# The last feed-forward's down product with tokens on partitions

### Which function is being tuned?

```python
def _act_quant(x, bits=8):
    qb = float(2 ** (bits - 1) - 1)
    scale = qb / jnp.clip(jnp.max(jnp.abs(x), axis=-1, keepdims=True), EPS, None)
    x_dq = jnp.clip(jnp.round(x * scale), -qb, qb) / scale
...
def _weight_quant(w):
    s = jnp.clip(jnp.mean(jnp.abs(w)), EPS, None)
    w_dq = jnp.clip(jnp.round(w / s), -1.0, 1.0) * s
...
h = _bitlinear(hidden_states, w_up, bits)      # 512 -> 1024
h = jnp.square(jax.nn.relu(h))
out = _bitlinear(h, w_down, bits)              # 1024 -> 512
...
t = _to_tokens(x)
t = t + _L1_ffn_ref(_ln_t(t), L1_ffn_w_up, L1_ffn_w_down)
x = _from_tokens(t, x)
```

### Which lines change?

The down product runs in two halves of 96 tokens, each with tokens on partitions (8 matmuls of 512 columns into one PSUM tile `psd`). ScalarE scales a half by the token's factor on its way to SBUF (`od`), TensorE turns it back in four transposes into `psf`, and VectorE adds the residual from there and writes the output tile. The diagonals, the spreading matmuls and GpSimd's add are gone; the second half of a slab's output is turned and added in the next turn (`fourth`).

```diff
-        psd = ctx.enter_context(nc.psum_tensor("ff_d", [P, 2, 512], F32))
+        psd = ctx.enter_context(nc.psum_tensor("ff_d", [P, 512], F32))
+        psf = ctx.enter_context(nc.psum_tensor("ff_f", [P, 512], F32))
...
+        def slab_turns(eng, turn):
+            turn(-2, 0, -1, second=False, third=False, fourth=False)
+            turn(-1, 1, -1, third=False, fourth=False)
+            turn(0, 0, 0, fourth=False)
+            turn(1, 1, 0)
+            with eng.Fori(1, B // 2 - 1) as i:
+                turn(i * 2, 0, i)
+                turn(i * 2 + 1, 1, i)
+            turn(B - 2, 0, B // 2 - 1, first=False)
+            turn(B - 1, 1, B // 2 - 1, first=False, second=False)
+            turn(B, 0, B // 2, first=False, second=False, third=False)
...
-                def spread_factors(b):
...
-                def go_down(b):
-                    pe.wait_ge(factors_sb, ready(b))
-                    pe.wait_ge(q2_sb, ready(b * 2 + 1))
+                def go_down(b, h):
+                    n = b * 2 + h
+                    pe.wait_ge(q2_sb, ready(n))
+                    pe.wait_ge(scaled, free(n, 1))
+                    for c in range(UK):
+                        last = nc.tensor.matmul(psd[0:HALF, :], q2s[:, c, HALF * h:HALF * h + HALF], wdn[:, c, :],
+                                                start=(c == 0), stop=(c == UK - 1))
+                    last.then_inc(down_done, 1)
+
+                def turn_out(b, h):
+                    n = b * 2 + h
+                    pe.wait_ge(scaled, ready(n))
+                    pe.wait_ge(out_done, free(n, 1))
                     for k in range(NK):
...
+                        last = nc.tensor.transpose(psf[:, HALF * k:HALF * k + HALF], od[h][:, P * k:P * k + P],
+                                                   s.ident[0:HALF, 0:HALF])
+                    last.then_inc(back_turned, 1)
...
                     if second:
                         go_up(b + 1, 1 - q, 0)
+                    if fourth:
+                        turn_out(b - 1, 1)
                     if third:
                         turn_q2(b, q, 0)
                         turn_q2(b, q, 1)
-                        spread_factors(b)
                     if second:
                         go_up(b + 1, 1 - q, 1)
                     if third:
-                        go_down(b)
+                        go_down(b, 0)
+                        go_down(b, 1)
                     if first:
                         turn_q1(b + 2, q)
-
-                turns(pe, turn)
+                    if third:
+                        turn_out(b, 0)
...
-                def down_factors(b):
-                    dve.wait_ge(factors, free(b, 1))
-                    factor_step.begin(b)
-                    factor_step(V.tensor_scalar(f2[:, :], am2[:, :], s.wscale[0:HALF, 1:2], None, ALU.mult))
-                    for h in range(2):
-                        last = V.tensor_scalar(diag[:, h, :], s.ident[0:HALF, 0:HALF], f2[:, h:h + 1], None, ALU.mult)
-                    last.then_inc(diag_done, 1)
+                def down_factors(b, q):
+                    dve.wait_ge(scaled, free(2 * b + 1, 4))
+                    V.tensor_scalar(f2[q][:, :], am2[:, :], s.wscale[0:HALF, 1:2], None, ALU.mult).then_inc(factors, 1)
...
-                def product(b, q, i):
...
+                def residual(b, q, h, i):
+                    dve.wait_ge(back_turned, ready(b * 2 + h))
+                    if h == 0:
+                        dve.wait_ge(xr_in[q], dma_ready(i))
+                        dve.wait_ge(sent[q], dma_free(i))
+                    in_time = lambda t: t.rearrange("p k (t c) -> p k t c", c=C)
+                    V.tensor_tensor(yo[q][:, :, :].rearrange("p k (c t) -> p k t c", t=T)[:, :, TH * h:TH * h + TH, :],
+                                    in_time(psf[:, 0:NK * HALF].rearrange("p (k x) -> p k x", k=NK)),
+                                    in_time(xr[q][:, :, HALF * h:HALF * h + HALF]), ALU.add).then_inc(out_done, 1)
...
                     if third:
                         copy_q2(b, 1)
+                    if fourth:
+                        residual(b - 1, 1 - q, 1, i + q - 1)
...
-                    if third:
-                        product(b, q, i)
                     if first:
                         copy_q1(b + 2, q)
-
-                turns(dve, turn)
+                    if third:
+                        residual(b, q, 0, i)
...
-                        nc.gpsimd.tensor_tensor(yo[q][:, :, :].rearrange("p k (c t) -> p k t c", t=T),
-                                                in_time(ya[q]), in_time(xr[q]), ALU.add).then_inc(out_done, 1)
...
-                def copy_factors(b):
+                def scale_out(b, q, h):
+                    n = b * 2 + h
                     act.wait_ge(factors, ready(b))
-                    nc.scalar.activation(fb[:, :].rearrange("p (h x) -> p h x", h=2),
-                                         psd[:, :, 2 * CT:2 * CT + HALF], ACT.Copy).then_inc(factors_sb, 1)
...
+                    act.wait_ge(down_done, ready(n))
+                    act.wait_ge(back_turned, free(n, 2))
+                    nc.scalar.activation(od[h][:, :], psd[0:HALF, :], ACT.Identity,
+                                         scale=f2[q][:, h:h + 1]).then_inc(scaled, 1)
...
-                    if third:
-                        copy_factors(b)
                     if second:
                         relu(b + 1, other, 1)
                         scale_square(b + 1, other, 0)
                         square(b + 1, other, 1)
+                    if third:
+                        scale_out(b, q, 0)
                     if first:
                         round_q1(b + 2, q)
                     if second:
                         scale_square(b + 1, other, 1)
-
-                turns(act, turn)
+                    if third:
+                        scale_out(b, q, 1)
```

More of the change, by code:

```diff
@@ L1708, in feed_forward @@
     with ExitStack() as ctx:
-        (slab_in, xr_in, sent, raw_turned, stats_done, quant_done, square_steps, scale_step, var_done,
+        (slab_in, xr_in, sent, raw_turned, stats_done, quant_done, square_steps, var_done,
          rstd_done, shift_done,
          tn_done, q1f_done, q1_done, q1_turned, q1_sb, dq_done, up_done, relu_done, squared, sq_scaled, scale2_done,
-         q2_done, q2_turned, q2_sb, diag_done, factors, factors_sb, down_done, product_done, out_done) = s.sems(
+         q2_done, q2_turned, q2_sb, factors, down_done, scaled, back_turned, out_done) = s.sems(
             "ff",
-            "slab_in*2 xr_in*2 sent*2 raw_turned stats_done quant_done square_steps scale_step var_done "
+            "slab_in*2 xr_in*2 sent*2 raw_turned stats_done quant_done square_steps var_done "
             "rstd_done shift_done "
             "tn_done q1f_done q1_done q1_turned q1_sb dq_done up_done relu_done squared sq_scaled scale2_done "
-            "q2_done*2 q2_turned q2_sb diag_done factors factors_sb down_done product_done out_done")
+            "q2_done*2 q2_turned q2_sb factors down_done scaled back_turned out_done")
         def sb(name, shape, dt=F32):
@@ L1723, in pair @@
             return [sb(f"{name}{q}", shape, dt) for q in range(2)]
-        xa, xr, ya, yo = (pair(n, [P, NK, CT]) for n in ("xa", "xr", "ya", "yo"))
+        xa, xr, yo = (pair(n, [P, NK, CT]) for n in ("xa", "xr", "yo"))
         tn = pair("tn", [HALF, 2, N])
@@ L1733, in feed_forward @@
         am, sc, dq = pair("am", [HALF, 2]), sb("sc", [HALF, 2]), pair("dq", [HALF, 2])
-        am2, sc2, f2 = sb("am2", [HALF, 2]), sb("sc2", [HALF, 2]), sb("f2", [HALF, 2])
-        diag = sb("diag", [HALF, 2, HALF])
-        fb = sb("fb", [P, CT])
+        am2, sc2, f2 = sb("am2", [HALF, 2]), sb("sc2", [HALF, 2]), pair("f2", [HALF, 2])
+        od = pair("od", [HALF, N])
         s.bst, s.mv, s.dm = sb("bst", [P, 2, 6]), sb("mv", [P, 2, 2, 2]), sb("dm", [P, 2])
@@ L1760, in load_residual @@
                 def load_residual(b, q):
-                    sp.wait_ge(out_done, free(b, 2))
+                    sp.wait_ge(out_done, free(b * 2 + 1, 4))
                     sp.dma_start(xr[q][:, :, :], x_in[b]).then_inc(xr_in[q], 16)
                 def store(b, q):
-                    sp.wait_ge(out_done, ready(b))
+                    sp.wait_ge(out_done, ready(b * 2 + 1))
                     sp.dma_start(x_out[b], yo[q][:, :, :]).then_inc(sent[q], 16)
@@ L1784, in _ @@
             def _(pe):
-                for sem in (raw_turned, q1_turned, up_done, q2_turned, factors, down_done):
+                for sem in (raw_turned, q1_turned, up_done, q2_turned, back_turned, down_done):
                     pe.sem_inc(sem, LEAD)
@@ L1823, in turn_q2, with turn @@
                     last.then_inc(q2_turned, 1)
-                def spread_factors(b):
-                    pe.wait_ge(product_done, free(b, 1))
-                    pe.wait_ge(diag_done, ready(b))
-                    for h in range(2):
```

(58 more changed lines are left out.)

### Where does the old version spend its time?

One profiled execution on the slowest core, in us unless ns is written; L12 is line 12 of the kernel. 1 busy time (PEld: TensorE's weight loads), 2 busy tenths in 40 slices (PEclk: granted clock), 3 DMA queues, 4 the chain that ended last, 5 costly groups with the idle time before them and its releaser, 6 DMA issues. The chain is left out here.

```text
span 1861.1 us, 28248 instructions
## 1 busy us (share of the span) xinstructions
PE 1435.1 (77%) x8462; PEld 1179.6 (63%) x8462; DVE 1113.9 (60%) x2381; ACT 751.4 (40%) x1181; POOL 635.8 (34%) x918
## 2 busy tenths in 40 slices
PE   4578899999464289999999945497999994277676
PEld 4467788887343278888888834395888883155554
DVE  4622488888465654444445335313788886688886
ACT  2412455555242033333333224222555552177775
POOL 1100065556310446555555421000455565011111
PEclk7778899999697579999999965697999997588988
DMA  6423012221374046556555377343122121112221
GB/s 200 144 82 88 9 60 76 68 68 60 113 229 150 12 121 124 108 97 130 122 120 110 38 200 221 99 113 124 44 76 68 59 76 51 43 51 83 94 76 60
DMA packets 95966, 179.95 MB, mean 97 GB/s; under 512 B 13937, under 2 KB 31905, under 8 KB 95909
## 3 DMA queue, kind: packets, MB, share of 16 engines
q1 hardware_dynamic: 71828, 135.52, 23.1%
q0 software_dynamic: 16384, 31.51, 9.8%
q10 hardware_dynamic: 7696, 12.22, 2.1%
HBM read 113.12 MB, written 66.10 MB: 96 GB/s over the span
## 5 line engine op out<-in xcount | busy, mean ns | idle before, releaser
L731 PE MATMUL g_y<-L_z,L_pt 128*128 128x192 f32 x1024 | 197.5, 337 | 1.5 <-ACT L_pt L944 0.5
L889 POOL TENSOR_TENSOR L_xr<-L_xr,L_lnb 128x192 f32<-128x192 f32 x128 | 106.3, 859 | 208.1 <-DMA L_xr<-x 112.2
L731 PEld LDWEIGHTS g_y<-L_z,L_pt 128*128 128x128 f32 x1024 | 167.4, 194 | 6.8 <-ACT L_pt L944 6.8
L1269 POOL DMA_INDIRECT sums<-x_yo,x_places x64 | 103.0, 1609 | 136.4 <-ACT x_yo L1472 126.3
L936 ACT ACTIVATE L_e<-g_s,L_nm 128x512 f32<-128x512 f32 x128 | 88.0, 687 | 79.2 <-DVE L_nm L777 78.2
L699 PE MATMUL g_z<-L_kw,L_xnT 96*128 96x192 f32 x512 | 97.0, 344 | 26.1 <-DVE L_v L807 26.1
L699 PEld LDWEIGHTS g_z<-L_kw,L_xnT 96*128 96x128 f32 x512 | 87.1, 198 | 38.2 <-DVE L_v L807 38.2
L1381 DVE TENSOR_TENSOR x_mid<-ex_g,x_sig 128x480 f32<-128x480 f32 (+1 forms) x48 | 31.3, 653 | 132.8 <-ACT x_sig L1463 125.5
L896 POOL TENSOR_TENSOR L_t<-L_rstd 128x48 f32<-128x48 f32 x96 | 29.2, 305 | 224.5 <-DVE L_rstd L831 219.5
L777 DVE TENSOR_REDUCE L_nm<-g_s 128x1 f32<-128x512 f32 x128 | 87.5, 684 | 27.6 <-PE g_s L708 26.8
L786 DVE SCALAR_TENSOR_TENSOR L_p<-L_e,L_rl,L_adj 128x512 f32<-128x512 f32 x128 | 99.2, 775 | 4.7 <-DVE L_rl L784 0.3
(11 more groups left out here) (281 smaller groups left out, 3843.8 us busy)
## 6 DMA issues: line engine op xcount, KB each, us to landing
xn_rows<-L_xnT SPq DMA_DIRECT2D x48, 384.0 KB, 3.5
L_xnT<-xn_rows SPq DMA_DIRECT2D x48, 384.0 KB, 3.4
x<-L_y SPq DMA_DIRECT2D x32, 384.0 KB, 2.5
L_xa<-in_x SPq DMA_DIRECT2D x16, 384.0 KB, 3.9
L_raw<-xn_rows SPq DMA_DIRECT2D x16, 384.0 KB, 3.4
L_xr<-in_x SPq DMA_DIRECT2D x16, 384.0 KB, 3.4
L_xa<-x SPq DMA_DIRECT2D x16, 384.0 KB, 3.9
sums<-L_raw ACTq DMA_DIRECT2D x16, 384.0 KB, 3.1
```

Source lines behind the costliest of these rows:

```text
L731: last = nc.tensor.matmul(out, pt[k % 2][:, P * c:P * c + P], z[q][:, c, :], start=False, stop=(c == NK - 1))
L889: last = nc.gpsimd.tensor_tensor(v_, v_, gain(s.lnb), ALU.add)
L1269: nc.gpsimd.indirect_dma_start(sums, row(places[e % 2][:, 1, t:t + 1]), yo[t % 4][:, :], None, compute_op=ALU.add).then_inc(sent[t % 4], 16)
```

### How fast was the old version?

| | before |
|---|---|
| time, median of 3 runs (lowest to highest) | 1864.14 us (1862.98 to 1868.24) |
| profiled execution | 1862.88 us, span 1861.1 us |
| whole span: TensorE, VectorE, ScalarE, GpSimd busy | 77%, 60%, 40%, 34% |
| stretch 1720 to 1760 us, busy of 40 us: TensorE | 28.42 us |
| same stretch: VectorE | 35.68 us |
| same stretch: ScalarE | 29.46 us |
| same stretch: GpSimd | 5.75 us |
| same stretch: granted TensorE clock (1 is full) | 0.94 |

### What happened to the run time?

New time over old: 0.9952, so close to no change.

The changed kernel takes 1853.86 us (median of 5 runs, 1853.51 to 1857.78), the kernel before 1864.1 us (5 runs, 1858.61 to 1868.24): a ratio of 0.9952, 95% interval 0.993 to 0.9973. It is faster by 10.2 us, where 25 us slower was forecast.

What follows compares the result with a forecast made beforehand. A cross-engine chain was taken to bound each last-stage turn; VectorE's gain was mostly eaten by TensorE, and the accumulator wait added a mean +1.7 us, +25 us over 15 turns: 1889 us, 8 in 10 between 1868 and 1907.

Steps and rivals of the forecast that it cites:

- a chain across engines: Last stage: each 13.97 us turn closes through VectorE, TensorE and ScalarE in sequence, although VectorE is the busiest engine.
- the single accumulator: Down product: second half waits for ScalarE's scaling of the first, behind relu, scaling and square; +1.5 to +2.7 us per turn.
- VectorE's gain: VectorE's part of the turn: two diagonal products and a rounding (678 ns best, 1430 median) go; a residual comes in.
- TensorE's two added sets of transposes: Ahead of the squares' transposes: about 0.5 us each, eating most of VectorE's gain; second up product stays at 5.9 us.
- one turn of 13.97 us: Last stage, sixteen slabs: each taken as a turn of this length, read between transpose ends at 1776.23 and 1790.20 us.
- The clock: Behind the square: the eight added matmuls of 512 columns take 1.9 us in fast and 3.1 in slow stretches.
- The residual on VectorE: VectorE's part of the turn: residual comes in at about 0.55 us, as the product of before, which has its size.
- The scaling on ScalarE: Behind the square: 0.77 us of scaling, with eight matmuls, takes the place of 1.14 us of rounding.
- The end of the stage: Tail after the turns: changes little, as GpSimd's add goes and the same halves stand one behind the other.
- The way to the other side: If VectorE's load sets the turn: about 1.1 us back per turn, 16 us in all, 1848 us; faster given 0.08.

### Why was the prediction wrong?

The main cause of the gain is that GpSimd's residual add no longer runs. In the kernel before it lay over VectorE's rounding of the squares and held it: 1.62 us in the mean of 13 turns against 0.68 alone. In each of these turns the rounding ended 0.54 to 0.55 us after the add's end, though it began between 0.26 and 1.39 us after the add's start. Leaving out that add in the kernel before (all but one column, so that the output lacks the residual) took the time from 1864.6 to 1845.1 us; putting an add of the same shape (1.56 us), which nothing waits for, beside the rounding of the changed kernel took it from 1853.9 to 1876.3 us; the same add beside VectorE operations that it does not hold left 1854.3 us. The rest of the change costs some 9 us (1853.9 us against the 1845.1 without the add), and so 10 us of gain remain. How the gain divides between the rounding itself and the clock that came back with it was not separated.

The forecast gave a turn nothing ahead of the second up product and +1.7 us from there on, and multiplied by 15 turns. Measured, in the mean of 13 turns, are -1.8 and +0.9 us.

Point by point:

- That the turn closes through a chain across engines, and not through VectorE's load: right. In the changed kernel, scaling the first half of the down product ahead of the second square, and not behind it, shortened the turn by 0.88 us without taking any work from VectorE.
- That the single accumulator makes the second half wait, at some 1.7 us a turn: right in kind and, at the full clock, in size. From the second up product's start to the next turn, turns at the full clock took 6.3 us before and 8.0 us after. In the mean over all turns it is 0.9 us (7.20 to 8.10), because the second up product itself, 2.8 us in the mean before, came down to 1.89 us.
- That VectorE's gain is mostly eaten by TensorE's two added sets of transposes, about 0.5 us each, so that the second up product starts as before, 5.9 us behind the end of the token transposes: **this step failed**. It starts 5.0 us behind it; before, it was 6.8 us in the mean of 13 turns (6.0 in the one turn that the forecast was read from). TensorE's groups follow one another faster than their own durations say: from the start of a set of four transposes to the start of the next group it is 0.34 us, so the two sets take 0.7 us and not 1.0. The spreading matmuls, which go, had occupied 0.49 us of the same stretch, and the forecast did not count that. VectorE's gain came through: TensorE's idle time ahead of the squares' transposes fell from 1.97 to 1.05 us a turn, nearly what the rounding lost (0.95 us). With the add put beside the rounding of the changed kernel, the rounding took 0.95 us more and this idle time came back to 2.01 us.
- That one turn of 13.97 us stands for the stage: wrong, and part of the same step. The 13 turns range from 12.46 to 16.77 us and take 14.55 in the mean. A rounding held for 2.1 us leaves TensorE idle for 2.7 us in four of them, and in all four the second up product behind the wait ran slowly (3.3 to 3.6 us).
- The clock was priced only for the added matmuls. It rose for all of them, from 0.89 to 0.99 in the middle of the stage. But it was not the cause by itself: six idle matmuls in TensorE's wait brought the kernel before from 0.89 to 0.95 and left it at 1865.1 us, with the add still in place and the rounding held for 1.89 us in the mean.
- The residual on VectorE, put at 0.55 us: 0.83 us measured. The scaling on ScalarE, put at 0.77 us: 0.67 measured. The end of the stage, put at little change: 2.6 us longer, with two halves of the last down products at 3.5 us, half the clock (granted clock 0.52).
- The way to the other side that was named gave 1848 us, from the faster rounding and the missing diagonals. The faster rounding was the right source, but not its condition, that VectorE's load sets the turn.

With an add left beside the rounding, the new form of the down product takes 1876 us: inside the range that was forecast, but 12 us above the kernel before and not 25. The forecast priced the down product's form, by this run about twice too high, and let the end of GpSimd's add count for next to nothing.

The Trainium skill, page "SBUF — State Buffer", section "Who interferes with whom", says that VectorE and GpSimd share a pair of ports; that a VectorE operation in a two-port mode contends for it, and one with two inputs in SBUF contends with a GpSimd operation that reads SBUF; and that whoever issues first keeps the pair for the whole instruction. The traces here agree: the held rounding ends 0.54 us after the add's end, and at the end of the kernel before, where the rounding began 0.16 us ahead of the add, it took 0.68 us and the add 2.20 in place of 1.83. Which mode the rounding ran in, no run here shows. The same section takes reductions, and operations with one operand in SBUF outside the two-port modes, out of this; so it was here, 0.83 us for the residual and 1.2 us for the maximum over 1024 columns, with and without an add beside them.

### What carries over to other kernels?

When an operation's minimum and median lie far apart (678 and 1430 ns here), look which other engine runs in the long ones, and whether the change takes that engine's work away; if the held operation lies on the chain, that may outweigh everything else in the diff. Before writing off one engine's gain because another engine has more to do in the same stretch, look whether that engine still waits there, and read several turns, not one. An accumulator that is used twice in a turn wants its first reader early in that engine's order: moving one scaling ahead of one square gave 15 us.

### What did the runs show of the hardware that was not expected?

- The smallest VectorE operations pay the hold in full: two elements a partition took 1.42 us in place of 0.16 under GpSimd's add, and 1.79 us in place of 0.21 at the end of the kernel before.
- A better clock brought no time: with TensorE kept busy in the kernel before, the granted clock went from 0.89 to 0.95, the rounding was held for 1.89 us in the mean in place of 1.62, and the time stayed within 0.15%.
- VectorE's residual add of 384 columns, which writes in steps of 12 elements, takes 0.83 us; the product of 384 columns in the kernel before, written without steps, took 0.55 us. Which of their differences costs this was not tried.
